# Earlier maxima, moved hops and products of zeros around slot 4 of a four-layer cross-attention kernel

**Profile.** One profiled execution on the slowest core, in us unless ns is written; L12 is line 12 of the kernel. 1 busy time (PEld: TensorE's weight loads), 2 busy tenths in 40 slices (PEclk: granted clock), 3 DMA queues, 4 the chain that ended last, 5 costly groups with the idle time before them and its releaser, 6 DMA issues.

```text
span 641.9 us, 12259 instructions
## 1 busy us (share of the span) xinstructions
PE 557.0 (87%) x4084; PEld 363.5 (57%) x4084; DVE 390.3 (61%) x1588; ACT 385.7 (60%) x963; POOL 153.4 (24%) x259
## 2 busy tenths in 40 slices
PE   8277999989999999997787978888899899888884
PEld 4134776767777777774454545455565565554442
DVE  1365556544455455428765899987867878768121
ACT  2123556676577567655845677786756665656661
POOL 6101100200110010004334475751411211112021
PEclk9555899999999999997776789899988999999997
DMA  4967410440171031003114041423533425310100
GB/s 136 239 113 178 114 56 23 122 98 8 32 200 51 3 86 42 9 16 85 29 39 92 10 119 34 105 65 77 131 71 71 110 71 106 77 29 0 28 11 10
DMA packets 61201, 46.45 MB, mean 72 GB/s; under 512 B 4281, under 2 KB 59641, under 8 KB 61141
## 3 DMA queue, kind: packets, MB, share of 16 engines
q1 hardware_dynamic: 58469, 43.62, 28.7%
q10 hardware_dynamic: 2672, 2.05, 1.3%
HBM read 28.05 MB, written 17.61 MB: 71 GB/s over the span
## 4 chain that ended last, share of the span: by engine, by line
PE 62%; DVE 19%; ACT 9%; issue 4%; DMA 3%; POOL 2%; SPq 0%; DVEq 0%; POOLq 0%; ACTq 0%
PE bank L819 21%; PE bank L827 8%; DVE negmax L1275 8%; PE bank L741 6%; PE bank L848 5%; PE bank L789 5%; PE bank L883 4%; PE bank L725 4%; ACT probs L1048 4%; PE bank L796 3%; DVE bank L1302 2%; DVE bank L1290 2%; DMA qstack<-q_dram 2%; DVE rest L1412 2%; PE bank L919 1%
## 5 line engine op out<-in xcount | busy, mean ns | idle before, releaser
L1275 DVE TENSOR_REDUCE negmax<-bank 128x2 f32<-128x154 f32 (+5 forms) x640 | 202.2, 369 | 19.2 <-PE bank L725 18.3
L1048 ACT ACTIVATE probs<-bank 128x512 f32<-128x512 f32 x280 | 153.8, 596 | 50.8 <-PE bank L741 34.5
L819 PE MATMUL bank<-early_late,probs 128*128 128x269 f32 x640 | 164.4, 402 | 3.8 <-DVE parts_out L1313 3.6
L819 PEld LDWEIGHTS bank<-early_late,probs 128*128 128x128 f32 x640 | 117.8, 191 | 36.2 <-issue 9.5
L1081 ACT ACTIVATE bank<-bank 128x256 f32<-128x256 f32 x160 | 59.4, 371 | 65.0 <-PE bank L819 63.8
L741 PE MATMUL bank<-qstack,kstack 54*128 54x256 bf16 (+1 forms) x640 | 66.1, 285 | 32.8 <-ACT probs L1048 13.0
L725 PE MATMUL bank<-kstack,qstack 48*128 48x256 bf16 x640 | 68.3, 291 | 16.0 <-DMA qstack<-q_dram 10.0
L1313 DVE COPY parts_out<-bank 128x13 f32<-128x13 f32 x160 | 26.0, 169 | 70.6 <-ACT bank L1081 70.0
L741 PEld LDWEIGHTS bank<-qstack,kstack 54*128 54x128 bf16 (+1 forms) x640 | 20.0, 95 | 85.5 <-ACT probs L1048 44.6
L1598 POOL TENSOR_TENSOR steered<-steered,semk 128x512 f32<-128x512 f32 x40 | 51.2, 1281 | 57.9 <-ACT steered L1028 57.9
L1576 POOL TENSOR_TENSOR early_late<-vals_wide,colscale 128x26 f32<-128x26 f32 x80 | 17.1, 236 | 174.2 <-PE bank L819 173.2
(11 more groups left out here) (117 smaller groups left out, 708.9 us busy)
## 6 DMA issues: line engine op xcount, KB each, us to landing
kstack<-k_dram SPq DMA_DIRECT2D x32, 240.0 KB
qstack<-q_dram SPq DMA_DIRECT2D x32, 240.0 KB, 4.7
k_dram<-ksplit SPq DMA_DIRECT2D x16, 240.0 KB, 3.7
q_dram<-qsplit SPq DMA_DIRECT2D x16, 240.0 KB, 2.3
k_dram<-ksplit SPq DMA_DIRECT2D x16, 160.0 KB, 2.9
q_dram<-qsplit SPq DMA_DIRECT2D x16, 160.0 KB, 2.0
early_late<-in_text SPq DMA_DIRECT2D x4, 512.0 KB
early_late<-in_text SPq DMA_DIRECT2D x4, 496.0 KB
```

Of the source, the lines that this page charges most:

```text
L819: ins = mm(out[:, 0:E + COLS], probs[:, n % 8, c, qt * P:(qt + 1) * P], text[:, batch(s) % 2, n % RING, c, 0:E + COLS], start=(c == 0), st ...
L1048: nc.scalar.activation(probs[:, n % 8].rearrange("p c q -> p (c q)"), source, ACT.Exp, scale=SCALE).then_inc(probs_ready, 1)
L1275: return nc.vector.tensor_reduce(dst[:, :, g:z], src[:, :, lo:hi].rearrange("p s (g k) -> p s g k", g=z - g), AX.X, ALU.max, negate=True)
```

**Starting point.**

| what | before |
| --- | --- |
| median of 3 runs | 639.74 us (639.73 to 646.87) |
| the profiled execution: time, span | 643.69 us, 641.9 us |
| PE busy | 557.0 us (87%) |
| DVE busy | 390.3 us (61%) |
| ACT busy | 385.7 us (60%) |
| POOL busy | 153.4 us (24%) |
| mean granted TensorE clock | 0.91 |

**Computes.**

```python
q_h, k_h = heads(x @ Wq), heads(text @ Wk)
text_out = softmax(q_h @ k_h.T * scale) @ heads(text @ Wv)
scores   = q_h @ heads(ip @ Wk_ip).T * scale
q_sem    = softmax((q @ k_text.T) * scale) @ text        # over all channels
sem      = (q_sem @ ip.T) * scale
ip_out   = (softmax(scores + 0.5 * sem) * spatial_mask) @ heads(ip @ Wv_ip)
x        = (text_out + ip_out) @ Wout + bout + x
```

**Modification.** It moves five quads of maxima scores ahead, so that slot 3 makes seven quads (two more) and slot 4 three; K hops of slots 4 to 7 go from step 1 to step 3; VectorE's part of the Q hop that is due at the first step of slot 4 goes between the last copies of the text at the end of slot 3; and TensorE multiplies a block of zeros by zeros, 512 columns in bf16, into bank 4, whose content is not read: three times each after step 2 and step 16 of slot 4, and twice after step 2 of slots 5, 6 and 7. Ahead of these products TensorE waits until bank 4 has been read.

```diff
--- before.py
+++ after.py
@@ -102,7 +102,8 @@
     return [list(range(i, min(i + n, units))) for i in range(0, units, n)]
 
 
-FIRST_QUADS = {-2: [[], [], [0], [1], [2]], -1: [[3], [], [], [], []], 0: [[4, 5], [6, 7], [8, 9], [10], [11, 12]]}
+FIRST_QUADS = {-2: [[], [], [0], [1], [2]], -1: [[3], [], [], [], []], 0: [[4, 5], [6, 7], [8, 9], [10], [11, 12]],
+               3: [[23], [24], [25, 26], [27, 28], [29]], 4: [[], [], [30], [31], [32]]}
 
 
 def score_units(s, h):
@@ -170,9 +171,9 @@
     "first": dict(K=[2], VW=[6, 10], VIP=[8], V=[11], M=[4, 13], Q=[18]),
     "text": dict(FULL=[0], PT=[4], K=[2], LATE=[3, 5], SEM=[6], SEMT=[8], V=[11], M=[13], AT=[9], WT=[15], OUT=[17],
                  EARLY=[16, 19], Q=[19]),
-    "after text": dict(FULL=[0], PT=[4], K=[1], LATE=[2, 3], SEM=[6], SEMT=[7], V=[11], M=[14], AT=[9], WT=[14], OUT=[16],
+    "after text": dict(FULL=[0], PT=[4], K=[3], LATE=[2, 3], SEM=[6], SEMT=[7], V=[11], M=[14], AT=[9], WT=[14], OUT=[16],
                        EARLY=[17, 18], Q=[18]),
-    "steered": dict(FULL=[0], PT=[4], K=[1], LATE=[4, 4], SEM=[5], SEMT=[6], V=[14, 18], M=[13], AT=[7], OUT=[10],
+    "steered": dict(FULL=[0], PT=[4], K=[3], LATE=[4, 4], SEM=[5], SEMT=[6], V=[14, 18], M=[13], AT=[7], OUT=[10],
                     EARLY=[16, 18], Q=[17]),
     "plain": dict(K=[2], LATE=[4, 5], V=[13, 16], M=[14], AT=[9], OUT=[13], EARLY=[16, 18], Q=[17]),
     "wide": dict(K=[5], LATE=[4, 4, 6, 6], V=[12, 14], M=[10], AT=[9], OUT=[13], EARLY=[16, 16], Q=[16]),
@@ -268,6 +269,9 @@
 FIRST, LAST = -3, SLOTS
 
 
+STREAM = {(4, 2): 3, (4, 16): 3, (5, 2): 2, (6, 2): 2, (7, 2): 2}
+
+
 def hops_at(step):
 
     s = step // H
@@ -390,6 +394,7 @@
 
         segmask = sb("segmask", [P, 3, KT, 4])
         ident = sb("ident", [P, P])
+        zeros = sb("zeros", [P, 512], BF16)
         identb = sb("identb", [P, P], BF16)
         ones = sb("ones", [P, P])
 
@@ -761,6 +766,16 @@
                         ins = score_for_max(*unit, k)
                         if k == 1:
                             ins.then_inc(s_full, 1)
+
+            def keep_streaming(s, h):
+
+                quads = quads_done(s) + h // 4 - 1
+                if quads > 0:
+                    pe.wait_ge(outT_ready, quads)
+                else:
+                    text_left(pe, B * H * QT)
+                for _ in range(STREAM[s, h]):
+                    mm(bank[4][:], zeros[:, 0:P], zeros[:], start=True, stop=True)
 
             def values_product(s, j, part):
                 l = layer(s)
@@ -990,6 +1005,8 @@
                     units = score_units(s, h)
                     if h % 2 == 0 or units:
                         score_pair(s, h, exp and h % 2 == 0, units)
+                    if (s, h) in STREAM:
+                        keep_streaming(s, h)
                     done = behind(s, h)
                     if done:
                         if u == values_step(s) and layer(done[0]) > 0:
@@ -1529,8 +1546,9 @@
                         for key in hops_at(s * H + h - stage):
                             if key[0] == "T":
                                 normalise(key, stage)
-                    for key in parts_at(s * H + h):
-                        hop(key)
+                    if s * H + h != B * H:
+                        for key in parts_at(s * H + h):
+                            hop(key)
                     for key in keys:
                         if key[0] not in ("T", "K", "Q"):
                             hop(key)
@@ -1541,6 +1559,9 @@
                 if s == B - 1:
                     for h in range(H - 5, H):
                         copy_text(s, h)
+                        if h == H - 4:
+                            for key in parts_at(B * H):
+                                hop(key)
                 if s == 2 * B + 1:
                     mark_segments(3, ((2, 4),))
 
@@ -1553,6 +1574,7 @@
                 ins.then_inc(pool_step, 1)
                 pool.wait_ge(pool_step, steps[0])
 
+            nc.gpsimd.memset(zeros[:], 0.0)
             nc.gpsimd.memset(ones[:], 1.0).then_inc(ones_ready, 1)
             nc.gpsimd.memset(colscale[:], 1.0).then_inc(scales_ready, 1)
             nc.gpsimd.memset(text[:, :, :, 1, :].rearrange("p b r e -> p (b r) e"), 0.0).then_inc(text_zeroed, 1)
```

**Effect.** New time over old: 1.0192, so slower.

| | before | after |
| --- | --- | --- |
| median of 4 runs | 641.01 us (639.73 to 646.87) | 652.49 us (648.83 to 655.68) |
| ratio to before, 95% interval | | 1.0192 [1.0158, 1.0225] |
| profiled execution: time, span | 643.69 us, 641.9 us | 655.68 us, 653.8 us |
| mean granted TensorE clock, profiled | 0.91 | 0.91 |

A forecast was written before the change was run, and what follows sets the result against it. The prediction took the VectorE and GpSimd chain at the head of slot 4, and TensorE at low clock in parts of slots 4 and 5, as bounds; 5 + 9 - 2 - 1, some 11 to 12 us saved, gave 628 us, range 617 to 640.

The forecast's parts named there:

- What bounds the head of slot 4: Head of slot 4: K's subtraction waits for GpSimd's 1.16 us piece of Q; TensorE has 0.90 us of work in 294 to 297.
- The terms of the sum: Whole kernel: 5 us and 9 us saved, 2 us paid in slot 3, 1 us for zeros; some 11 to 12 us gained.
- 5 us saved by the shift and the broken wait: Slots 3 and 4: moving maxima into slot 3 and ending K's wait for GpSimd's piece of Q saves 5 us.
- 9 us from the clock: Slots 4 and 5: 18 to 26 us of full-speed TensorE time lost; zeros keep about two thirds of the clock, 9 us.
- 2 us paid in slot 3: Slot 3, bound by TensorE: 5.8 us of moved VectorE maxima come nearly free, against about 2 us more of TensorE.
- The zeros: Gaps of TensorE: 13 products of zeros cost at most 7.4 us, mostly in gaps, so 1 us is charged.
- The strongest way to the other side: Zeros come too late to hold the clock, and slot 3's two quads a block make TensorE wait for score banks: 643 us.
- The profile as a base: Slots 4 and 5: TensorE is the limit at low clock; in 351 to 354 full at 0.50, VectorE has 0.26 us.

**Why the prediction was wrong.**

The prediction forecast 628 us, a gain of 12 us; the change took 652.49 us. The main cause: the change moves K of slots 5 to 7 from step 1 to step 3, and that alone, made in the kernel before, makes it 2.3% slower (654.49 us, ratio 1.0226 [1.0195, 1.0258]); with this one figure put back, the rest of the change takes 639.45 us, ratio 0.9993 [0.9978, 1.0008]. At step 1 TensorE makes K while VectorE still has maxima to do. At step 3 K's sixteen products lie around the products with the values, and for 5 us no scores come out of TensorE: VectorE, which before is busy 24.8 of 27.0 us between the transposes of the attention output of slots 6 and 7, then stands 3.1 to 4.2 us idle once in each of these slots. In slot 6 TensorE, without K at step 1, has only 0.83 us of work in the 3 us ahead of that run, and the mean granted clock in the run's own two stretches of 3 us is 0.64 and 0.79. K's later pieces also come to stand ahead of GpSimd's sums of the softmaxes, TensorE waits 2.0 us for those, and the clock falls to 0.50 for about 10 us behind it. Moving the later pieces alone, with this wait and the low clock behind it, cost 0.8% (645.97 us). Working through the wait with products of zeros, so that the clock held behind it, gave back about 4 us (650.54 us), and some 10 us of loss stayed at a median clock of 0.9285, no lower than before (0.927). So the larger part, some 9 us, comes with TensorE's own products of K at step 3. How it divides between the packed run and the low clock within it stays open: the transposes moved two steps later were meant to take the wait away alone, but brought a new wait of 5.3 us and gave back nothing (654.23 us).

Point by point:

- *What bounds the head of slot 4.* The prediction let the chain there run through VectorE and GpSimd. Right as read: VectorE waited for GpSimd's piece of Q, and TensorE's 0.90 us of work in 3 us was followed by the low clock.
- *The terms of the sum* (5 us and 9 us saved, 2 us and 1 us paid). The step that failed first is that the sum had no term for K in slots 5 to 7. The prediction priced K's move by the wait that it takes away at the head of slot 4. The same edit stands in the line for slots 5 to 7, where no such wait was shown, and there it cost 13 to 15 us.
- *5 us saved by the shift and the broken wait.* Too large. The wait was broken and another took its place: after the change TensorE waits at the head of slot 4 for VectorE's scalings of `pfull`, and has 0.44 us of work in 297 to 300. From the first products with the context in slot 4 to those in slot 5 it took 41.1 us instead of 43.6 to 44.8 us in the five profiled kernels whose slot 4 is as before. With slot 3 counted in, from its transposes on, that leaves 80.2 us instead of 81.0 to 82.1 us: 1 to 2 us saved, with all that the clock gave there.
- *9 us from the clock.* This step failed too: part of the clock came back, the time did not. With K of slots 5 to 7 put back, the median clock over all executions rose from 0.927 to 0.937, about 6 us of full-speed clock (0.010 of 640 us), and the median time went from 639.87 to 639.45 us, which is no change. In its profile the clock from 288 to 333 us is 0.85, against 0.73 to 0.79 with slot 4 as before; yet TensorE's waits on record from 288 to 349 us are 13.9 us in all, against 15.0 us before, and over half of them are now for ScalarE (7.4 us against 4.4 us). This fits a TensorE that reaches the next wait for VectorE or ScalarE sooner; no run measures how much of the clock went that way. Without the zeros slot 4 took 42.5 us instead of 41.1 us, so they are worth 1.3 us there.
- *2 us paid in slot 3.* Right: from the transposes of slot 3 to the first products with the context in slot 4 it takes 39.1 us instead of 37.4 us, 1.7 us more, in all three profiled kernels with the moved maxima. This takes half or more of what slot 4 gains.
- *The zeros.* The prediction counted 13 products; the diff has 12. They take 0.82 us for three and 0.60 to 0.61 us for two in the timeline, 3.5 us in all, and cost nothing that shows: without them the change took 656.57 us.
- *The strongest way to the other side* looked at slot 3, where TensorE might wait for its score banks, and at zeros that come too late, and gave 643 us. TensorE waited only 0.5 us for the score banks in slot 3. The other side came through slots 6 and 7, which the prediction did not look at.
- *The profile as a base.* The profiled execution of before took 643.69 us at a mean clock of 0.91, with a median of 640 us at a clock of 0.927 in later executions: part of the low clock in its rows was not there in a usual run. From 333 to 360 us the clock is 0.63 in it, and 0.85 to 0.87 in the four other profiled kernels that differ from it only from slot 5 on. From 351 to 354 us, where the prediction took TensorE for the limit because it was full at 0.50, they have 0.92 to 1.00.

**What to carry to other kernels.**

When a line of a schedule is edited for one stage, look at every stage that the line serves, and price the edit in each from its own rows: here the same move broke a wait in slot 4 and made new ones in slots 6 and 7. Work of an in-order engine belongs where the engine that waits for it has a backlog, and two blocks without output for that engine should not lie in one step. Clock that is won back is time only where TensorE ends the last wait, so price it by the share of the stretch that TensorE bounds, and take the low clock from more than one execution: here a mean clock higher by 0.010 gave no time.

**What the runs showed of the hardware.**

A scaling of 128x77 fp32 on VectorE from SBUF to SBUF takes 0.25 us as a rule (line 1399, eight in an execution: least 244 ns, median 252 ns). Once in each of the three profiled kernels with the moved hops it took 2.32 us. In the changed kernel that was the one that began at 295.68 us, while GpSimd ran two instructions back to back, from 295.56 to 297.94 us; it ended when they had. In the kernel before, where it began outside such a pair, none took over 255 ns. The Trainium skill says in "SBUF — State Buffer", section "SBUF: two separate sides", that VectorE, in a mode that uses two ports, and GpSimd take a shared pair of ports as an exclusive lock, held for a whole instruction, and that the loser is blocked meanwhile. This trace agrees, with 2.32 us against 0.25 us, here through two instructions of GpSimd. That the lock is the reason was not tried by a run of its own, and no run shows in which mode the scaling ran.

The granted clock varies from one execution to the next with the same program: 0.91 and 0.925 among the four of the change, with times of 655.68 and 648.83 us.
